# Gathers of a mixture layer moved into the attention layer behind it, a smaller ring of exponentials, and another order of an attention opening

## The chip, the cores and the metric

One core of a Trainium2 chip runs the whole program. The metric is device time in microseconds of one execution; a kernel's time is the median of its runs.

## The reference

Eight layers run one after another on a residual stream x of 8 batches x 512 tokens x 256 features (float32). In the kernel they are called L0x, L0f, L1x, L1f, L2x, L2f, L3x, L3f. Each adds its result of a normalized x to x:

```python
x = x + _L0_xcond_ref(_layernorm(x), ctx, ctx, tau, delta, ...)   # L0x: attention over ctx, 16 heads of 16
x = x + _L0_ffn_ref(_layernorm(x), ...)
x = x + _L1_xcond_ref(ctx, _layernorm(x), ...)
x = x + _L1_ffn_ref(_layernorm(x), ...)                            # L1f: 16 experts, two for each token
x = x + _L2_xcond_ref(_layernorm(x), ctx, ctx, tau, delta, ...)   # L2x: attention over ctx, 16 heads of 16
x = x + _L2_ffn_ref(_layernorm(x), ...)                            # L2f: masked self-attention
...
# L1f: out[t] = w0[t] * y[expert0(t), t] + w1[t] * y[expert1(t), t] (+ biases)
# L0x, L2x: softmax((q k^T * tau + delta) / 4) v Wo + bo; q from x, k and v from ctx
```

## The kernel before

X (the stream) stays in SBUF as 32 tiles of 128 tokens, 4 to a batch. Every layer is a class with one method for each engine (`sync` for SP's DMA queue, `tensor`, `vector`, `scalar`, `gpsimd`). Each engine runs the layers' programs in order, written out by hand, and waits on semaphores. Nothing is scheduled by the machine: the order of the code on an engine is the order of the work. All layers share one memory block, the arena, and a layer begins when `layer_done` has been counted up by DVE at the end of the layer before.

**L1f (`TopTwo`).** Tokens are sorted by expert into 80 tiles, each tile goes through its expert, and SP writes the 80 results to `scr_y` in DRAM (semaphores `y_out`). Then POOL issues, for each batch, 8 indirect DMAs (2 experts x 4 tiles, L2119) that gather a batch's rows into `Y[b % 2]`, two batches deep; DVE waits for a batch's 8, adds each tile with its weight to X (L2233 and L2239, one `scalar_tensor_tensor` a tile, 8 a batch) and counts `x_up`, on which POOL's gather of the batch after next waits. After the eighth batch DVE counts `layer_done`.

**L0x, L2x (`Attention`, not grouped), L2f (`Attention`, grouped).** An opening makes the projections of batches 0 and 1, then a main loop runs over 8 batches x 16 heads x 4 tiles. HEAD is the order of the opening's pieces on TensorE and ACT, for each of the two batches: `xt` (transposes of the normalized x), `q`, `k`, `v` (projections), two pieces of each. A piece runs on TensorE, and ACT copies it out of PSUM; TensorE's piece n waits for ACT's copy of piece n-2. ACT starts its copies when DVE has counted `ready`, which stands behind the statistics of batches 0 and 1, the normalization of batch 0 (L201) and two memsets of V. Behind batch 0's copies ACT fills the constant rows of all keys, `edges` (L691), and then copies batch 1's pieces. POOL computes the power for each normalization (L211), splits q and k into bf16 parts (L798 to L804; DVE does so for k of batch 0, L869 to L871) and adds the bias to v (L813). DVE, once it has normalized batch 1 (which needs `xn` free of batch 0's transposes) and split k, fills the constant rows of the queries (L918, L921). SP stores the parts to DRAM and loads them back as stacked operands (L455 to L466).

In the main loop TensorE runs for each tile a "maxima" matmul two chunks ahead (a chunk is 4 heads, 16 tiles; L558) and a scores matmul (L588). DVE reduces each maxima tile (L943), ACT takes the exponential of each scores tile (L736) into PT, and TensorE multiplies one key tile of the four heads of the chunk before with V (L604, `values`) at the second tile of each head. PT holds two chunks, 8 heads x 4 tiles = 32 tiles; the first exponential of a chunk waits until `values` of the chunk two before is done (`o_ps`, counted once a chunk).

Of the kernel before, what the change touches and what calls it, by code (L numbers as in the profile page):

```python
# [19 lines left out]
P = 128  # L20
# [45 lines left out]
def build(nc, A, out):  # L66
    ctx = ExitStack()
    with ctx:
# [162 lines left out]
        class Attention:  # L231
# [48 lines left out]
            def __init__(self, n, index, nth, grouped):  # L280
                self.n, self.index, self.grouped = n, index, grouped
                self.nth = nth
                g = Arena().get
# [11 lines left out]
                self.PT = [g([P, T, S]) for _ in range(2 * HJ)]  # L295
# [6 lines left out]
                self.bof, self.bor = (self.PT[6][0:3, t, 0:D] for t in range(2))  # L302
                self.bop = self.PT[6][0:3, 2:4, :].rearrange("p a b -> p (a b)")[:, 0:3 * D]
                self.bopb = self.PT[7][0:3, 0, 0:D // 2].bitcast(BF16)
# [17 lines left out]
                else:  # L322
# [4 lines left out]
                    self.tauq, self.qb = g([P, B]), g([P, KD, B])  # L327
                s = lambda k: sem(n + "_" + k)
                self.norm = Norm(TURNS.get(n, 0), 0)
# [8 lines left out]
            def count(self):  # L338
# [17 lines left out]
                for b in range(2):  # L356
                    for kind, r in self.HEAD[2 * g:]:
                        add(kind, b, r)
# [3 lines left out]
                for b in range(B + 1):  # L362
                    for n in range(H):
# [8 lines left out]
                        "s_exp": B * H * T, "o_ps": B * HT, "o_cp": B * HT, "side_ps": len(order),  # L372
# [135 lines left out]
            def tensor(self, pe):  # L508
# [4 lines left out]
                for b in range(2):  # L513
                    for kind, r in self.HEAD[2 * g:]:
                        self.side_tensor(pe, kind, b, r)
# [75 lines left out]
            def values(self, pe, b, i, k):  # L591
# [10 lines left out]
                for j in range(HJ):  # L602
                    h = HJ * i + j
                    ins = pe.matmul(psB[HP * j:HP * j + HP, 2, :], self.V[b % 2][:, k, h * VH:h * VH + HP],  # L604
                                    self.PT[h % (2 * HJ)][:, k, :], start=(k == 0), stop=(k == T - 1),
# [9 lines left out]
                if k == T - 1:  # L615
                    ins.then_inc(self.o_ps, 1)
# [62 lines left out]
            def scalar(self, a):  # L679
# [6 lines left out]
                for b in range(2):  # L686
                    for kind, r in self.HEAD[2 * g:]:
                        self.side_scalar(a, kind, b, r)
# [40 lines left out]
            def exp(self, a, b, h, k):  # L729
                n = (b * H + h) * T + k  # L730
                if k == 0 and h % HJ == 0:
                    c = b * HT + h // HJ
                    if c >= 2:
                        a.wait_ge(self.o_ps, self.base["o_ps"] + c - 1)
                a.wait_ge(self.s_ps, self.base["s_ps"] + n + 1)
                a.activation(self.PT[h % (2 * HJ)][:, k, :], psS[:, n % self.NB, :], ACT.Exp).then_inc(self.s_exp, 1)  # L736

            def heads(self, a, b, i):
                c = b * HT + i
                a.wait_ge(self.o_ps, self.base["o_ps"] + c + 1)  # L740
# [42 lines left out]
            def gpsimd(self, q):  # L783
# [23 lines left out]
                def spread_values(b):  # L807

                    if b >= 2:
                        q.wait_ge(self.o_ps, base["o_ps"] + (b - 1) * HT)  # L810
# [7 lines left out]
                if not self.grouped:  # L818
                    self.norm.gpsimd(q, 0)
                    self.norm.gpsimd(q, 1)  # L820
                q.wait_ge(self.ready, base["ready"] + 1)
                q.wait_ge(self.late_in, base["late_in"] + self.N_L)
                for b in range(2):
# [3 lines left out]
                    spread_values(b)  # L827
                for b in range(B - 2):
# [4 lines left out]
                    parts(b + 2, "q")  # L833
                    parts(b + 2, "k")
# [3 lines left out]
            def vector(self, v):  # L838
# [8 lines left out]
                else:  # L847
                    self.norm.stats(v, ch, 0)
# [5 lines left out]
                    ch.link(v.memset(self.V[0], 0.0))  # L854
                    self.norm.stats(v, ch, 1)
# [18 lines left out]
                for i in range(2):  # L874
# [5 lines left out]
                    self.negated(v, ch, 0, i)  # L880
                late = []
                for b in range(B + 1):
                    for n in range(H):
                        i, j = n // HJ, n % HJ
                        to, ti = self.ahead(b, i)
                        run = b < B and to < B
                        if g and run and j == 0:
                            self.queries(v, to, ti)
                        for q in range(T):
# [6 lines left out]
                            if b + 2 < B and not g and n == 0:  # L896
# [2022 lines left out]
```

## Time and profile before

| what | us |
|---|---|
| median of 3 runs (3735.68 to 3741.7) | 3738.47 |
| the profiled execution, its own time | 3736.97 |
| its span in the trace | 3735.2 |
| stretch of L1f's gathers and adds, from the first gather (1548.58) to L2x's first load (1635.13) | 86.6 |
| L2x from its first load to the first DVE reduction of its main loop (1710.60) | 75.5 |

Times in the trace count from the span's start. PE is TensorE, PEld its weight loads, DVE VectorE, ACT ScalarE, POOL GpSimd, SPq the DMA queue of SyncE. A row of the timeline gives start, length, engine, line, operation, what it writes and reads, shape and count, and in brackets how long the engine had been idle and what ended that.

### The profile page before, as it was taken

How to read it: one execution, taken by the hardware profiler on the slowest of the kernel's cores; microseconds unless marked ns; L12 is line 12 of the kernel's file. 1: busy time of each engine (PE TensorE's matmuls, PEld its weight loads, DVE VectorE, ACT ScalarE, POOL GpSimd, SP SyncE). 2: the span in 40 equal slices, each digit the busy share in tenths (PEclk: the TensorE clock that was granted, in tenths of full speed). 3: DMA queues.
4: the chain of work that ended last, by engine and by line, in shares of the span. 5: the costliest groups of instructions: out<-in, count | busy, mean ns of one | idle time of the engine just before them, and what ended most of it. 6: DMA issues, size and time to landing. Idle time of an engine off the chain costs nothing.

```text
span 3735.2 us, 45165 instructions
## 1 busy us (share of the span) xinstructions
PE 3001.6 (80%) x14840; PEld 1577.4 (42%) x14841; DVE 2160.4 (58%) x4708; ACT 1654.0 (44%) x3038; POOL 739.1 (20%) x984
## 2 busy tenths in 40 slices
PE   5999996890976777428999993579999887798998
PEld 2333332440865645213334333424434335665555
DVE  6777775579253645347777754366666644553223
ACT  2766665477221133125666660246656651221221
POOL 3232210000010633453222200122122101003003
PEclk8999998995976599758999996779999997799999
DMA  4323220012012223323322211122222201222113
GB/s 124 92 72 89 75 66 30 0 74 96 15 40 97 84 89 95 90 93 82 97 67 75 85 26 37 51 79 64 82 74 59 61 19 48 90 113 78 40 40 106
DMA packets 179385, 260.68 MB, mean 70 GB/s; under 512 B 26665, under 2 KB 145746, under 8 KB 178546
## 3 DMA queue, kind: packets, MB, share of 16 engines
q1 hardware_dynamic: 165618, 221.37, 19.6%
q0 software_dynamic: 13568, 36.72, 3.2%
q8 instruction: 117, 1.92, 0.2%
q14 instruction: 82, 0.67, 0.1%
HBM read 169.81 MB, written 87.39 MB: 69 GB/s over the span
## 4 chain that ended last, share of the span: by engine, by line
PE 65%; DVE 14%; ACT 8%; issue 5%; POOL 5%; DMA 2%; SPq 1%; DVEq 0%; POOLq 0%; ACTq 0%
PE psB L604 9%; PE psS L588 8%; PE psB L558 6%; PE psS L2463 4%; PE psB L645 3%; DVE arena L943 3%; ACT arena L736 3%; PE psS L1973 2%; DVE arena L1727 2%; PE psB L2484 2%; PE psS L645 2%; PE psS L1221 2%; PE psS L1503 2%; POOL arena L2119 2%; PE psS L558 2%
## 5 line engine op out<-in xcount | busy, mean ns | idle before, releaser
L736 ACT ACTIVATE arena<-psS 128x512 f32<-128x512 f32 x1536 | 874.6, 600 | 583.5 <-PE psS L588 577.0
L943 DVE TENSOR_REDUCE arena<-psB 128x1 f32<-128x512 f32 x1196 | 794.9, 686 | 337.6 <-PE psB L558 328.4
L588 PE MATMUL psS<-arena 103*128 103x512 bf16 x1536 | 590.5, 387 | 33.4 <-ACT arena L736 24.7
L558 PE MATMUL psB<-arena 101*128 101x512 bf16 x1196 | 479.0, 402 | 71.9 <-ACT arena L727 41.9
L604 PE MATMUL psB<-arena 128*32 128x512 f32 x3072 | 415.5, 615 | 4.7 <-ACT arena L736 4.7
L943 DVE TENSOR_REDUCE arena<-psS 128x1 f32<-128x512 f32 x340 | 233.3, 686 | 88.1 <-PE psS L558 85.6
L558 PEld LDWEIGHTS psB<-arena 101*128 101x128 bf16 x1196 | 117.9, 99 | 345.1 <-DVE arena L943 198.7
L588 PEld LDWEIGHTS psS<-arena 103*128 103x128 bf16 x1536 | 150.1, 99 | 225.1 <-ACT arena L736 143.0
L798 POOL TENSOR_TENSOR arena<-arena 128x256 bf16<-128x256 f32 x180 | 112.7, 658 | 625.2 <-ACT arena L773 593.8
L211 POOL TENSOR_TENSOR rstd<-lnA,nhalf 128x4 f32<-128x4 f32 x48 | 48.9, 1018 | 849.8 <-DVE lnA L168 607.6
L2463 PE MATMUL psS<-arena 128*128 x312 | 146.3, 612 | 22.1 <-ACT arena L2561 21.9
L558 PE MATMUL psS<-arena 101*128 101x512 bf16 x340 | 134.7, 396 | 12.6 <-DMA arena<-scr_k 8.9
L1727 DVE TENSOR_REDUCE arena<-arena 128x1 f32<-128x1024 f32 x96 | 116.3, 1214 | 44.8 <-ACT arena L1600 43.9
L2713 DVE TENSOR_TENSOR arena<-arena,psS 128x512 f32<-128x512 f32 x39 | 26.8, 688 | 191.0 <-ACT arena L2569 191.0
L645 PE MATMUL psB<-xnT,arena 128*128 128x512 f32 x168 | 90.6, 666 | 46.1 <-ACT xnT L763 25.3
L604 PEld LDWEIGHTS psB<-arena 128*32 128x32 f32 x3072 | 61.3, 108 | 147.6 <-issue 141.0
L1973 PE MATMUL psS<-arena 128*128 x320 | 92.0, 412 | 31.2 <-issue 30.2
L1570 PE MATMUL psS<-arena 128*128 128x256 f32 x192 | 44.2, 394 | 89.8 <-DVE arena L1794 89.8
L813 POOL TENSOR_TENSOR arena<-arena 128x256 f32<-128x256 f32 x96 | 58.2, 637 | 277.3 <-PE psS L612 182.2
L800 POOL TENSOR_TENSOR arena<-arena 128x256 f32<-128x256 f32 x180 | 112.8, 659 | 0.0
L637 PE MATMUL psB<-ident,xn 128*128 128x128 f32 x64 | 11.5, 310 | 124.0 <-DVE xn L201 122.5
L804 POOL TENSOR_TENSOR arena<-arena 128x256 bf16<-128x256 f32 x180 | 110.4, 645 | 3.5
(526 smaller groups left out, 5263.6 us busy)
## 6 DMA issues: line engine op xcount, KB each, us to landing
scr_q<-arena SPq DMA_DIRECT2D x48, 384.0 KB, 2.9
scr_k<-arena SPq DMA_DIRECT2D x48, 384.0 KB, 4.0
arena<-scr_q SPq DMA_DIRECT2D x96, 192.0 KB, 2.9
arena<-scr_q SPq DMA_DIRECT2D x288, 64.0 KB, 2.8
arena<-scr_k SPq DMA_DIRECT2D x96, 192.0 KB, 3.2
arena<-scr_k SPq DMA_DIRECT2D x288, 64.0 KB, 3.0
scr_y<-arena SPq DMA_DIRECT2D x119, 128.0 KB, 1.7
arena<-in_ctxT SPq DMA_DIRECT2D x16, 512.0 KB, 3.9
```

The lines of the kernel that those rows point to most:

```text
L558: pe.matmul(self.MB[m % len(self.MB)], self.QS[0:MAXROW, h, t * P:(t + 1) * P], self.KS[0:MAXROW, h, :], start=True, stop=True).then_inc(s ...
L588: pe.matmul(psS[:, n % self.NB, :], self.KS[0:self.USED, h, k * P:(k + 1) * P], self.QS[0:self.USED, h, :], start=True, stop=True).then_in ...
L604: ins = pe.matmul(psB[HP * j:HP * j + HP, 2, :], self.V[b % 2][:, k, h * VH:h * VH + HP], self.PT[h % (2 * HJ)][:, k, :], start=(k == 0), ...
L645: ins = pe.matmul(to, w[:, k, r * P:(r + 1) * P], x[:, k, :], start=(k == 0), stop=(k == KD - 1))
L736: a.activation(self.PT[h % (2 * HJ)][:, k, :], psS[:, n % self.NB, :], ACT.Exp).then_inc(self.s_exp, 1)
L798: q.tensor_tensor(to[1][:, k, c], f32[:, k, c], to[0][:, k, c], ALU.subtract)
L800: ins = q.tensor_tensor(f32[:, k, c], f32[:, k, c], to[0][:, k, c], ALU.subtract)
L804: ins = q.tensor_tensor(to[2][:, k, c], f32[:, k, c], to[1][:, k, c], ALU.subtract)
L943: v.tensor_reduce(self.nm[:, t, h:h + 1], self.MB[m % len(self.MB)], AXX, ALU.max, negate=True).then_inc(self.a_max, 1)
L1727: return v.tensor_reduce(self.mc[:, col, i:i + 1], src, AXX, ALU.max, apply_absolute_value=True)
L1973: ins = pe.matmul(psS[:, q % 2, 0:2 * I1], self.xgT[q % 2][:, k * P:(k + 1) * P], self.gu[:, bass.ds(e * KD + k, 1), :].rearrange("p a f - ...
L2463: ins = pe.matmul(self.banks(i)[:, c, :], self.xgT[i % 2][:, k * P:(k + 1) * P], w[:, bass.ds(e * KD + (KD + k), 1), :].rearrange("p a f - ...
```

## The change

Four things are edited.

1. L1f's gathers and adds leave L1f. `gather(q, b)` (POOL, 8 indirect DMAs) and `add(v, b, c, t)` (DVE, one tile) become methods of L1f that L2x calls as its `prior`. L1f's DVE ends when `y_out` is complete. In L2x POOL issues gather 0, the power of batch 0, gather 1, the power of batch 1; after the opening's parts gathers 2 and 3; and in loop iteration b gather b+4 between the parts of q and k. DVE adds batch 0 ahead of its statistics, batch 1 ahead of its, batch 2 ahead of the main loop, and in loop iteration b batch b+3, one tile at the start of each of the heads 8 to 15.
2. PT becomes a ring of 24 tiles (`place` gives each exponential a slot; slots of a key tile come free when `values` of it is done). `o_ps` is counted at each key tile; the exponentials of tiles 0 and 2 of each head wait on it.
3. The freed memory keeps L1f's `w`, `row` and `Y` alive at the arena's end (TAIL).
4. In L0x and L2x batch 0's opening runs in the order FIRST (k, k, v, v, xt, xt, q, q).

```diff
+            RING = 6 * T
+            FIRST = ("k", 0), ("k", 1), ("v", 0), ("v", 1), ("xt", 0), ("xt", 1), ("q", 0), ("q", 1)
...
-                self.PT = [g([P, T, S]) for _ in range(2 * HJ)]
+                self.ring = g([P, self.RING, S])
...
+            def opening(self, b):
+                return self.HEAD[2:] if self.grouped else self.HEAD if b else self.FIRST
+            def place(self):
+                free, self.slot, self.freed = [(k, 0) for k in range(self.RING)], {}, {}
+                for c in range(B * HT):
+                    for j in range(HJ):
+                        for k in range(T):
+                            self.slot[c, j, k], self.freed[c, j, k] = free.pop(0)
+                            if k == 1 and c:
+                                free += [(self.slot[c - 1, h, j], (c - 1) * T + j + 1) for h in range(HJ)]
...
-                if k == T - 1:
-                    ins.then_inc(self.o_ps, 1)
+                ins.then_inc(self.o_ps, 1)
...
-                if k == 0 and h % HJ == 0:
-                    c = b * HT + h // HJ
-                    if c >= 2:
-                        a.wait_ge(self.o_ps, self.base["o_ps"] + c - 1)
+                if k == 0 or k == 2:
+                    last = max(self.freed[at], self.freed[at[0], at[1], k + 1])
+                    if last:
+                        a.wait_ge(self.o_ps, self.base["o_ps"] + last)
...
-                    self.norm.gpsimd(q, 0)
-                    self.norm.gpsimd(q, 1)
+                    for b in range(2):
+                        if self.prior:
+                            self.prior.gather(q, b)
+                        self.norm.gpsimd(q, b)
...
+                if self.prior:
+                    for b in (2, 3):
+                        self.prior.gather(q, b)
...
                     parts(b + 2, "q")
+                    if self.prior and b + 4 < B:
+                        self.prior.gather(q, b + 4)
                     parts(b + 2, "k")
...
+                    self.added(v, 0)
                     self.norm.stats(v, ch, 0)
...
+                    self.added(v, 1)
                     self.norm.stats(v, ch, 1)
...
+                self.added(v, 2)
                 late = []
...
+                        if self.prior and b + 3 < B and n >= H // 2:
+                            self.prior.add(v, b + 3, (n - H // 2) // T, n % T)
...
+            def added(self, v, b):
+                if self.prior:
+                    for c in range(2):
+                        for t in range(T):
+                            self.prior.add(v, b, c, t)
+                    v.wait_ge(self.prior.x_up, B + b + 1)
...
+            def gather(self, q, b):
+                if b >= 2:
+                    q.wait_ge(self.x_up, B + b - 1)
+                for c in range(2):
+                    for t in range(T):
+                        n = b * T + t
+                        q.indirect_dma_start(self.Y[b % 2][:, c, t, :], None, scr_y, ...)
+            def add(self, v, b, c, t):
+                n = b * T + t
+                if c == 0 and t == 0:
+                    v.wait_ge(self.gath[b % 2], 16 * 2 * T * (b // 2 + 1))
+                if c == 1 and t == 0:
+                    v.wait_ge(self.x_half, b + 1)
+                ins = v.scalar_tensor_tensor(out=X[:, n, :], in0=self.Y[b % 2][:, c, t, :], ...)
...
-                for b in range(B):
-                    v.wait_ge(self.gath[b % 2], 16 * 2 * T * (b // 2 + 1))
...
-                v.wait_ge(self.x_up, 2 * B)
+                v.wait_ge(self.x_up, B)
+                for u in range(2):
+                    v.wait_ge(self.y_out[u], 16 * NT // 2)
                 v.sem_inc(layer_done, 1)
```

## Rows read from the trace of the kernel before

**Rows 1.** Busy time by stretch: window, length, engines (instructions), granted PE clock, DMA.

```profile
1548.00:1635.00 87.00, 0.00 (x0) 0.00 (x0) 26.71 (x64) 0.00 (x0) 62.08 (x64) 0.50 0.33 97
...
1776.00:1842.00 66.00, 63.83 (x342) 25.52 (x339) 48.36 (x93) 44.02 (x83) 17.85 (x29) 1.00 0.26 75
```

**Rows 2.** Timeline of L1f's gathers and adds, first and last batch.

```profile
1548.58 0.94 POOL L2119 DMA_INDIRECT arena<-scr_y,arena  x1 [21.81 <-DMA scr_y<-arena]
...
1557.33 0.95 POOL L2119 DMA_INDIRECT arena<-scr_y,arena  x1 [0.30 <-issue]
...
1560.10 1.67 DVE L2233 SCALAR_TENSOR_TENSOR X<-arena,X 128x256 f32<-128x256 f32 x4 [17.72 <-DMA arena<-scr_y,arena]
...
1561.80 1.67 DVE L2239 SCALAR_TENSOR_TENSOR X<-arena,X 128x256 f32<-128x256 f32 x4
...
1633.37 1.67 DVE L2239 SCALAR_TENSOR_TENSOR X<-arena,X 128x256 f32<-128x256 f32 x4
```

**Rows 3.** Timeline of L2x's opening up to the signal ready.

```profile
1635.13 0.34 SPq L405 DMA_DIRECT2D arena<-in_L2x_wq  x1
...
1639.88 1.41 DVE L159 BATCH_NORM_STATS2 bst<-X 128x6 f32<-128x256 f32 x4 [4.83 <-DMA arena<-in_L2x_wk]
...
1642.28 1.09 POOL L211 TENSOR_TENSOR rstd<-lnA,nhalf 128x4 f32<-128x4 f32 x1 [12.43 <-DVE lnA L168]
...
1646.10 1.41 DVE L159 BATCH_NORM_STATS2 bst<-X 128x6 f32<-128x256 f32 x4
...
1650.03 0.58 ACT L763 COPY xnT<-psB 128x512 f32<-128x512 f32 x1 [104.10 <-DVE arena L858]
```

**Rows 4.** Timeline of L2x's opening behind ready, up to the main loop.

```profile
1650.06 1.05 DVE L201 TENSOR_SCALAR xn<-X,lnA,rstd 128x256 f32<-128x256 f32 x3
...
1651.03 0.41 DVE L862 TENSOR_SCALAR arena<-arena 8x512 f32<-8x512 f32 x1
...
1651.25 3.75 PE L645 MATMUL psB<-xnT,arena 128*128 128x512 f32 x4 [4.30 <-ACT xnT L763]
...
1653.23 0.68 DVE L866 TENSOR_TENSOR arena<-arena 8x512 bf16<-8x512 f32 x1
...
1657.53 1.88 PE L645 MATMUL psB<-arena 128*128 128x512 f32 x4
...
1657.73 1.45 ACT L773 ACTIVATE arena<-psS,arena 128x512 bf16<-128x512 f32 x2 [1.24 <-PE psS L645]
...
1662.55 1.48 DVE L869 TENSOR_TENSOR arena<-arena 128x1024 bf16<-128x1024 f32 x1 [8.64 <-ACT arena L773]
...
1665.32 7.11 ACT L691 ACTIVATE arena<-ident,arena 32x8192 bf16<-32x8192 f32 x1
...
1682.37 0.30 SPq L466 DMA_DIRECT2D arena<-scr_d  x1
...
1685.96 0.60 PE L558 MATMUL psB<-arena 101*128 101x512 bf16 x2
...
1695.67 2.42 POOL L813 TENSOR_TENSOR arena<-arena 128x256 f32<-128x256 f32 x4
...
1710.60 0.69 DVE L943 TENSOR_REDUCE arena<-psS 128x1 f32<-128x512 f32 x1 [3.68 <-PE psS L558]
```

**Rows 5.** Timeline of the main loop, a chunk's first exponential, which has two waits.

```profile
1784.21 0.38 PE L588 MATMUL psS<-arena 103*128 103x512 bf16 x1
...
1784.62 0.60 ACT L736 ACTIVATE arena<-psS 128x512 f32<-128x512 f32 x1 [0.19 <-PE psS L588]
```

**Rows 6.** Line L736, the exponentials: who waited for them (us, times).

```profile
  PEld psS L588: 143.0, 258
  PE psS L588: 24.7, 60
```

**Rows 7.** Line L2090, L1f's scatters beside a busy DVE: ns min/median/max.

```profile
L2090 POOL DMA_INDIRECT scr_r<-arena x64: 956/960/2225, 1212.4 to 1312.5; - x64
```

More of the change, by code:

```diff
@@ L294, in __init__ @@
                 self.Vst = g([P, T, D])
-                self.PT = [g([P, T, S]) for _ in range(2 * HJ)]
+                self.ring = g([P, self.RING, S])
+                self.PT = [self.ring[:, T * k:T * k + T, :] for k in range(self.RING // T)]
                 self.nm = g([P, T, H])
@@ L327, in __init__ @@
                     self.tauq, self.qb = g([P, B]), g([P, KD, B])
+                assert not prior or ar.at <= prior.TAIL, ar.at
                 s = lambda k: sem(n + "_" + k)
+                self.place()
                 self.norm = Norm(TURNS.get(n, 0), 0)
@@ L356, in count @@
                 for b in range(2):
-                    for kind, r in self.HEAD[2 * g:]:
+                    for kind, r in self.opening(b):
                         add(kind, b, r)
@@ L513, in tensor @@
                 for b in range(2):
-                    for kind, r in self.HEAD[2 * g:]:
+                    for kind, r in self.opening(b):
                         self.side_tensor(pe, kind, b, r)
@@ L604, in values @@
                     ins = pe.matmul(psB[HP * j:HP * j + HP, 2, :], self.V[b % 2][:, k, h * VH:h * VH + HP],
[L605 removed]
+                                    self.ring[:, self.slot[b * HT + i, j, k], :], start=(k == 0), stop=(k == T - 1),
                                     skip_group_check=True)
@@ L686, in scalar @@
                 for b in range(2):
-                    for kind, r in self.HEAD[2 * g:]:
+                    for kind, r in self.opening(b):
                         self.side_scalar(a, kind, b, r)
@@ L896, in vector @@
                             if b + 2 < B and not g and n == 0:
+                                if self.prior and q == 0:
+                                    v.wait_ge(self.prior.x_up, B + b + 3)
                                 self.norm.stats_part(v, ch, b + 2, q)
@@ L1854, in __init__ @@
                 self.e, self.w1, self.w2 = g([P, T]), g([P, T]), g([P, T])
-                self.w = [g([P, B * T]) for _ in range(2)]
                 self.M = [g([P, B * T, E1]) for _ in range(2)]
@@ L1866, in __init__ @@
                 self.cap = [g([P, B * T], U32) for _ in range(2)]
-                self.row = [g([P, B * T], U32) for _ in range(2)]
                 self.nt, self.end, self.one16 = (g([P, E1]) for _ in range(3))
@@ L1881, in __init__ @@
                 self.yx = [g([P, D]) for _ in range(2)]
+                assert ar.at <= self.TAIL, ar.at
+                ar.at = self.TAIL
+                self.w = [g([P, B * T]) for _ in range(2)]
+                self.row = [g([P, B * T], U32) for _ in range(2)]
                 self.Y = [g([P, 2, T, D]) for _ in range(2)]
@@ L2783, in sort @@
                     v.tensor_copy(self.te, self.tef).then_inc(self.slot_ok, 1)
-        layers = [Attention("L0x", 0, 0, False), QuantFFN("L0f", 1), Windowed("L1x", 2, 0), TopTwo("L1f", 3),
-                  Attention("L2x", 4, 1, False), Attention("L2f", 5, 2, True), Windowed("L3x", 6, 1), TopOne("L3f", 7)]
+        first, quant, near = Attention("L0x", 0, 0, False), QuantFFN("L0f", 1), Windowed("L1x", 2, 0)
+        routed = TopTwo("L1f", 3)
+        layers = [first, quant, near, routed, Attention("L2x", 4, 1, False, prior=routed), Attention("L2f", 5, 2, True), Windowed("L3x", 6, 1), TopOne("L3f", 7)]
         block = ctx.enter_context(nc.Block())
```

56 lines of the change are left out of this document (24 added, 32 removed).

## The prediction

> **What bounds the kernel now.** I read the busy times by stretch first, then the timeline of the stretch that stands out, then the opening behind it step by step. In the main loop of L2x TensorE is busy 63.8 of 66 us at full clock, DVE 48.4, ACT 44.0, POOL 17.9: TensorE is the bound there, and DVE has 17.6 us to spare [rows 1]. In the 87 us before L2x, TensorE and ACT do nothing at all, DVE works 27 us, POOL 62 [rows 1]. The timeline shows why: POOL issues 64 gathers one after another, each 0.95 us and 0.30 us apart, so a batch's first gather to the DVE add that needs all eight takes 1560.10 - 1548.58 = 11.52 us, and the eight adds take 3.37 us [rows 2]. From one gather to the next is 1.25 us, 64 of them are 80 us, and they set that stretch. Nothing of L2x starts before the last add (1635.04).
>
> The opening of L2x then depends on one signal, ready. ACT's first copy comes at 1650.03, and its wait was ended by DVE's memset [rows 3]. Behind it the reader is to see two chains that end almost together: TensorE and ACT in turn up to the first maxima matmul (1685.96), and DVE's split of k (1662.55) and, behind it, its fill of the constant rows, which lets SP load the stacks (last issue 1682.37) [rows 4].
>
> **Gathers.** Time to ready, counted from the same first gather (1548.58). Before: 1650.03 - 1548.58 = 101.45 us. After, in the order of POOL's and DVE's code:
> - POOL now waits for DVE's layer_done too: a hop as from the last add's end (1635.04) to SP's first issue (1635.13), 0.1.
> - Gather 0 to landing 11.52, its adds 3.37, the new wait on x_up 0.1 [rows 2].
> - Statistics of batch 0 up to POOL's power: 1642.28 - 1639.88 = 2.40; the power 1.09 [rows 3].
> - Gather 1 stands behind that power in POOL's code, so it cannot run while batch 0 is added: gap 0.3, landing 11.52, adds 3.37, x_up 0.1. DVE's scaling, normalization and memset of batch 0 (between 1642.28 and 1646.10 before [rows 3]) lie beside it and cost nothing.
> - Statistics of batch 1, memsets, ready: 1650.03 - 1646.10 = 3.93 [rows 3].
>
> The sum is 0.1 + 15.0 + 2.4 + 1.1 + 15.3 + 3.9 = 37.8 us, so ready comes 101.45 - 37.8 = **63.6 us earlier**. The weights' loads (4.83 us of waiting before [rows 3]) now lie beside gather 0. They share DMA engines with it; the whole load took less than half of gather 0's 11.5 us, so I allow 0 to 2 us.
>
> Batch 2 stands between DVE's first two chunks of maxima and the main loop. POOL comes free for gather 2 when it has spread v of batch 1: 1695.67 + 2.42 = 1698.09, which is ready + 48.1 [rows 4]; add 0.3 + 11.52 + 3.37 + 0.1 and DVE goes on at ready + 63.4. Before, its first reduction of the loop came at ready + 60.6 (1710.60), after 3.68 us of idling. Late by 2.8; the reordered opening (below) may let POOL off 0.9 earlier. TensorE has three maxima banks and three tiles of work in them, but DVE sets the pace of the loop's first heads, so I charge **+2.5** (bounds 0 and 6). Gather 3 keeps POOL until about ready + 69, ahead of the power of batch 2, which DVE reaches at about the same time: nothing more. Gathers 4 to 7 lie in the 48 us of each 66 in which POOL is idle [rows 1]; between the parts of q and of k they push the parts of k by up to 10 us, and SP stores these a batch later.
>
> The 40 adds in the loop (batches 3 to 7, 1.67 us for four [rows 2]) are 17 us of DVE work, 3.4 a batch against 17.6 spare. Hidden they cost 0, all on the path 17. TensorE may be three maxima tiles ahead of DVE, but some of the heads 8 to 15 also hold residual adds and head scalings; nearest to hidden: **+2**.
>
> **The order k, v, xt, q.** TensorE can now project k of batch 0 while it waits for ready, so those two pieces leave the chain; before, the transposes did. Estimated from ready, by [rows 4]: ACT copies k (1.45); TensorE's v, slow as q was behind the long idling (3.75, the second piece I put at 2.6 between that and 1.88); two transposes and copies of 0.58 [rows 3], partly side by side, 1.6; q two pieces of up to 1.88, its copy 1.4: about 14.5 to the start of the key-row fill, before 15.3 (1665.32). Fill 7.11 and batch 1 follow as before: -0.8 at the first maxima. The other chain is longer: DVE's normalization of batch 1 waits for transposes that now come at about ready + 9.2; with 1.4 for it (1.05 for three of four tiles) and 2.9 for delta's splits (1651.03 to 1653.91) the split of k begins at ready + 13.5 instead of 12.5 (1662.55), and fill and stacks move +1.0. The stacks had 3.6 us from last issue to first use (1682.37 to 1685.96), of which a DMA takes most. The later of both: **+0.2** in L2x, **+0.4** in L0x, whose opening has the same code without gathers; bounds -1 and +2 each.
>
> **The ring.** It removes 8 tiles and must not make ACT wait. A slot is reused 8 tiles after the head in which its key tile's `values` was issued: the lag between `values` and the exponential that overwrites is about 7 tiles, before 3 at a chunk's start. So there is no new stall. ACT gets two waits a head instead of one in four heads, some 640 more in three layers. The trace has such a case: a chunk's first exponential, with two waits, begins 0.03 us after its scores matmul ends (1784.59 to 1784.62) [rows 5]. I take 0. Upper bound: TensorE waits for exponentials 318 times of 1536 [rows 6]; a fifth of 640 at the whole 0.03 us is 4 us. The finer counting of `o_ps` adds no instruction.
>
> **Sum.** -63.6 + 2.5 + 2 + 0.2 + 0.4 + 0 = -58.5 us. The profiled execution took 3736.97, so 3678.5; it lay 1.5 us under the median of the runs, so the forecast is **3680**.
>
> **Rivals.**
> - *POOL is slowed beside DVE.* Before, the gathers ran beside an almost idle DVE. Now gather 1 lies beside DVE's normalization and memset, gather 2 beside its reductions. L1f's scatters beside a busy DVE took 0.96 in the median but up to 2.23 us [rows 7]. If all 16 gathers of 1 and 2 took 2.2 instead of 0.95, 20 us of the gain go: 3700; a few of them only: 3684. For: the row's maximum. Against: its median. The Trainium skill ("SBUF — State Buffer", section "SBUF: two separate sides") says that DVE in a two-port mode locks GpSimd out of the port through which it writes descriptors, so that such DMAs seem to stand still; by that rule gather 1 would wait for each such DVE instruction, and the median in [rows 7] bears it out only now and then. Chance of 3692 or more by this or the next: 0.13.
> - *The adds are paid in full.* DVE at a head's start delays the maxima that TensorE needs; 17 in place of 2: 3695. Against it, DVE's spare time [rows 1].
> - *More is gained.* Both delays of +2.5 and +2 vanish: 3675.5; v runs warm and the stacks come 1 us earlier in each opening instead of later: 3673 and, with two warm pieces of v (2.6 us) off each chain, 3668: below 3670 0.08.
> - *Slower than before.* ACT's waits: if each of the 640 delayed its exponential and TensorE with it by more than 58.5/640 = 91 ns, the gain is gone; at 0.15 us the time is 3680 + 96 = 3776. For: every exponential lies between two scores matmuls that share two banks. Against: 0.03 us at a double wait [rows 5], and TensorE waits for ACT at one exponential in five. 0.02.
> - *It does nothing:* gathers would have to be hidden already. TensorE idles through them [rows 1]; 0.01.
>
> **Chances and range.** My forecast, 3670 to 3692, has 0.76; more gain 0.08; slowed POOL or paid adds 0.13; no change 0.01; slower 0.02. 0.2% of this time is 7.5 us, about what a measurement can tell from no change. Faster 0.97, same 0.01, slower 0.02. The range 3667 to 3697 reaches to the gain of 3668 and to the adds in full (3695), and leaves out the far ends of slowed POOL (3700 and both together).
>
> **What would show it.** The stretch without TensorE between L1f and L2x shrinks from about 100 us to about 38, with two projections of k in it. ready (ACT's first copy) comes 37 to 39 us after the first gather; gather 1 starts behind POOL's power, not behind gather 0. DVE's adds of batch 2 end about 2 us after the loop's first maxima are ready. The loop's batches keep their length within 0.5 us. The key-row fill comes 14 to 15 us behind ready, the first maxima about 36. I am wrong if a gather takes well over 1.25 us beside DVE, if the loop's batches grow by microseconds, or if the opening waits for another signal than ready.

## The result and the profile after

The changed kernel takes 3704.46 us (median of 4 runs, 3700.52 to 3707.36) against 3737.07 of the kernel before beside it (4 runs, 3735.26 to 3741.7): ratio 0.9915, 95% interval 0.9901 to 0.9928. It is 32.6 us faster, where 58.5 were forecast, and lies above the range of 3667 to 3697. The profiled execution took 3700.52 with a span of 3698.7: 36.4 us less than before, by stretch as follows. "Loop" is from a layer's first exponential to its last.

| stretch | before | after | difference | forecast |
|---|---|---|---|---|
| start to L0x's first exponential | 89.7 | 92.4 | +2.7 | +0.4 |
| L0x's loop | 522.0 | 523.6 | +1.6 | 0 |
| to the first gather | 936.9 | 937.0 | +0.1 | 0 |
| first gather to ready | 101.45 | 39.5 | -62.0 | -63.6 |
| ready to the first maxima | 35.9 | 39.3 | +3.4 | +0.2 |
| first maxima to L2x's first exponential | 25.1 | 26.4 | +1.4 | +2.5 |
| L2x's loop | 522.0 | 534.8 | +12.8 | +2 |
| to L2f's first exponential | 236.8 | 236.6 | -0.2 | 0 |
| L2f's loop | 605.5 | 607.8 | +2.3 | 0 |
| from there to the end | 659.8 | 661.3 | +1.5 | 0 |

The last stretch has no edit in it, and in the runs below it lies between 655.9 and 664.6; its 1.5 us can't be told from that spread. Nor can the size of L2f's 2.3: six kernels with this same L2f run its loop in 605.8 to 610.8, three with the old one in 605.2 to 605.7.

First the busy times of the changed kernel by stretch, the gathers' remainder and a batch of the loop, columns as in [rows 1]:

```profile
1553.00:1592.00 39.00, 6.58 (x8) 2.52 (x8) 15.79 (x53) 0.00 (x0) 17.38 (x18) 0.54 0.34 98
1728.00:1794.00 66.00, 62.09 (x328) 24.47 (x330) 53.61 (x98) 42.38 (x80) 26.26 (x37) 1.00 0.33 89
```

The 87 us of [rows 1] have become 39, with two projections of k in them. But in 66 us of the loop TensorE is busy for 62.1 where it was 63.8: it waits more. The exponentials of L2x, before and after, show by their first and last start how long the loop is:

```profile
L736 ACT ACTIVATE arena<-psS x512: 570/597/672, 1711.0 to 2233.0; 128x512 f32<-128x512 f32 x171
```
```profile
L757 ACT ACTIVATE arena<-psS x512: 571/598/667, 1658.2 to 2193.0; 128x512 f32<-128x512 f32 x171
```

Next the timeline of the changed kernel's opening of L2x, which answers to [rows 2 to 4]:

```profile
1552.96 0.94 POOL L2168 DMA_INDIRECT arena<-scr_y,arena  x1 [21.99 <-DVEq L2294]
...
1566.31 3.38 DVE L2179 SCALAR_TENSOR_TENSOR X<-arena,X 128x256 f32<-128x256 f32 x8 [19.74 <-DMA arena<-scr_y,arena]
...
1572.12 1.08 POOL L211 TENSOR_TENSOR rstd<-lnA,nhalf 128x4 f32<-128x4 f32 x1 [9.45 <-DVE lnA L168]
...
1573.36 1.01 POOL L2168 DMA_INDIRECT arena<-scr_y,arena  x1 [0.15 <-issue]
...
1585.09 3.38 DVE L2179 SCALAR_TENSOR_TENSOR X<-arena,X 128x256 f32<-128x256 f32 x8 [9.11 <-DMA arena<-scr_y,arena]
...
1592.44 1.27 ACT L794 ACTIVATE arena<-psB,arena 128x512 bf16<-128x512 f32 x2 [42.31 <-DVE arena L888]
...
1607.62 7.11 ACT L711 ACTIVATE arena<-ident,arena 32x8192 bf16<-32x8192 f32 x1
...
1617.18 1.46 SPq L465 DMA_DIRECT2D scr_k<-arena  x2
...
1618.68 0.94 SPq L434 DMA_DIRECT2D arena<-in_ctxT  x1
...
1624.76 1.96 PE L665 MATMUL psB<-arena 128*128 128x512 f32 x4 [3.10 <-DMA arena<-in_ctxT]
...
1631.73 0.60 PE L579 MATMUL psB<-arena 101*128 101x512 bf16 x2
...
1654.35 3.38 DVE L2179 SCALAR_TENSOR_TENSOR X<-arena,X 128x256 f32<-128x256 f32 x8 [2.04 <-DMA arena<-scr_y,arena]
...
1657.82 0.69 DVE L986 TENSOR_REDUCE arena<-psS 128x1 f32<-128x512 f32 x1
```

The two gathers, the power between them and ready stand in the forecast's order. At 1618.68 SP issues the load of batch 1's context, behind its stores of batch 0's parts (L465), 26.2 us after ready (before 21.8: 1671.86), and TensorE waits 3.10 us for it. The batch-2 adds end at 1657.73, just ahead of DVE's first reduction of the loop. The chain of work that ended last has these transfers in it, start and length:

```profile
1561.72 4.49 DMA arena<-scr_y,arena
...
1618.68 5.94 DMA arena<-in_ctxT
...
1652.17 4.86 DMA arena<-scr_d
```

The last landing of gather 0 took 4.49 us beside the weight loads, that of gather 1 2.74.

Last, the timeline of the changed kernel's loop, batch 1, where heads 12 and 13 grow (POOL's split of k, and DVE's rounding of the maxima to bf16, two small instructions a chunk):

```profile
1774.54 2.41 POOL L819 TENSOR_TENSOR arena<-arena 128x256 bf16<-128x256 f32 x4
1775.24 4.12 DVE L997 CAST arena<-arena 128x16 bf16<-128x16 f32 x1
1776.92 2.40 POOL L821 TENSOR_TENSOR arena<-arena 128x256 f32<-128x256 f32 x4
...
1779.39 0.18 DVE L998 TENSOR_TENSOR arena<-arena 128x16 bf16<-128x16 f32 x1
...
1779.72 0.38 PE L648 MATMUL psB<-identb,arena 128*128 128x128 bf16 x4
```

In the kernel before, the same copy, 1.25 us after the start of POOL's split (1822.00), is this one:

```profile
1823.25 0.60 DVE L954 CAST arena<-arena 128x16 bf16<-128x16 f32 x1
```

In the changed kernel the copy lasts 4.12 us. It begins 0.70 us after POOL's split and ends with POOL's second run of four subtractions (L821); below, such a copy is called held. DVE's next reductions, and with them TensorE's maxima, stand behind it. In batches 1 to 3 heads 12 and 13 together take 1.9 to 2.0 us longer than before, in batch 0, where not the copy but the subtraction behind it (L998) is held, for 4.14 us, they take 5.8 longer; batches 4 and 5, in which no gather is issued, don't have it.

### The profile page after: what moved, and what is told of

It reads as the page before. It is cut to its first block, busy times and chain, and to the rows that moved or that the text cites. A ratio compares the mean times of both kernels' runs of the same rounds, so it can differ in the third digit from the quotient of the medians.

```text
span 3698.7 us, 45811 instructions
## 1 busy us (share of the span) xinstructions
PE 3009.6 (81%) x14840; PEld 1579.9 (43%) x14841; DVE 2173.9 (59%) x4708; ACT 1655.6 (45%) x3038; POOL 738.4 (20%) x984
## 4 chain that ended last, share of the span: by engine, by line
PE 65%; DVE 15%; ACT 8%; issue 5%; POOL 4%; DMA 2%; SPq 1%; ACTq 0%; DVEq 0%; POOLq 0%
PE psB L625 9%; PE psS L609 8%; PE psB L579 6%; PE psS L2513 4%; DVE arena L986 3%; ACT arena L757 3%; PE psB L665 3%; PE psS L2019 2%; DVE arena L1770 2%; PE psB L2534 2%; PE psS L1264 2%; PE psS L1546 2%; ACT arena L794 2%; PE psS L665 2%; PE psS L579 2%
## 5 line engine op out<-in xcount | busy, mean ns | idle before, releaser
L794 ACT ACTIVATE arena<-psB,arena 128x512 bf16<-128x512 f32 x116 | 78.0, 727 | 81.9 <-DVE arena L888 42.3
L821 POOL TENSOR_TENSOR arena<-arena 128x256 f32<-128x256 f32 x180 | 109.9, 641 | 0.0
```

Source lines behind the costliest of these rows:

```text
L794: ins = a.activation(to, src, ACT.Identity, bias=bias, scale=scale)
```

## The experiments

Theories after the result: (A) L2x's loop grows because the gather stands ahead of POOL's split of k; (B) the opening is late because of the new order and SP's queue behind it; (C) ACT's extra waits make each batch 0.3 us longer. Rivals: the adds in the loop, paid by DVE, for A; the gathers' share of the DMA engines for B; noise for C.

### Gather behind the split

```diff
-                    if self.prior and b + 4 < B:
-                        self.prior.gather(q, b + 4)
                     parts(b + 2, "k")
+                    if self.prior and b + 4 < B:
+                        self.prior.gather(q, b + 4)
```

> In the loop POOL issues the gather of batch b+4 behind the split of k instead of ahead of it; nothing else differs from the changed kernel (3704.5). Theory (collision): the gather pushed the split of k by 10 us onto the end of a chunk, where DVE's two small copies of the maxima (0.2 us each) wait about 4 us for POOL. Then heads 12 and 13 of batches 0 to 3 of L2x lose their 5.8 + 3 x 2.0 us: L2x's loop goes from 534.8 to about 523, the time to about 3693. Rival (the adds themselves, one a head on DVE, or the gathered data's share of the DMA engines): the loop stays at 533 to 535 us and the time at 3703 to 3706, since adds and gathers are as many as before.

Measured: 3691.81 us (3688.12 to 3694.14), ratio 0.9883 [0.9865, 0.9901] to the kernel before; by the two ratios some 12 us less than the changed kernel. Exponentials of L2x, then the same place in batch 1, of this kernel:

```profile
L757 ACT ACTIVATE arena<-psS x512: 571/598/667, 1659.4 to 2183.8; 128x512 f32<-128x512 f32 x171
```
```profile
1770.40 2.42 POOL L819 TENSOR_TENSOR arena<-arena 128x256 bf16<-128x256 f32 x4 [9.64 <-ACT arena L794]
1771.58 0.67 DVE L997 CAST arena<-arena 128x16 bf16<-128x16 f32 x1
```

The loop falls from 534.8 to 524.4, with all 40 adds still in it; the copy lasts 0.67. The adds aren't the cause, the gather's place is.

### The old order

```diff
-                return self.HEAD[2:] if self.grouped else self.HEAD if b else self.FIRST
+                return self.HEAD[2:] if self.grouped else self.HEAD
```

> Batch 0's opening in L0x and L2x goes back to xt, q, k, v; gathers, ring and adds stay as in the changed kernel. Theory (the new order costs): k of batch 1 no longer waits for its context, which SP loads behind the later stores of the parts; L0x's loop begins at 89.7 to 90.2 instead of 92.4 us, and from ready to the first maxima L2x takes about 36 instead of 39.3 us; the time falls by 5 to 6 us to about 3699. Rival (the order gains as it was meant to, and the late start has another cause, such as the gathers' share of the DMA engines): L0x's loop still begins at 92 us or later, the time rises.

Measured: 3699.92 (3695.69 to 3703.62), 0.9905 [0.9885, 0.9925]. L0x begins at 89.87 (after 92.44, before 89.72), and L2x's first exponential comes 102.3 us after the first gather instead of 105.2. By this the new order cost 2.6 and 2.9 us; kernels with the changed kernel's opening of L0x begin its loop at 91.4 to 92.4, so about 1 us of that is spread. The loop of L2x grew to 537.5, which gives most of the gain in L2x back. Heads 0 and 1 of batch 0 take 6.94 and 3.82 instead of 3.95 and 2.14, since the opening now ends before gather 2 and its adds do; but heads 12 and 13 of that batch take 4.7 less, as its subtraction is held for 1.8 us only, so that batch 0 stays as it was (68.1, after 68.4). What grew are batches 1 and 2 (73.0 and 72.7, after 71.4 and 71.3); why isn't shown.

### The new order, context first

```diff
-                parts(0)
-                context(1)
+                if not g:
+                    context(1)
+                parts(0)
+                if g:
+                    context(1)
```

> The new order stays, but SP issues the load of batch 1's context ahead of the stores of batch 0's parts, not behind them (in L0x and L2x). Theory (the late context alone makes the new order cost): TensorE's waits of 2.5 and 3.1 us for the context go; L0x's loop begins at about 90 instead of 92.4, L2x's first maxima come about 36.3 instead of 39.3 us behind ready; the time falls by about 5 us to 3699. Rival (the stacks behind DVE's later fill are the limit anyway): the wait for the context goes, but the first maxima come no more than 1 us earlier; the time stays within 2 us.

Measured: 3695.81 (3693.56 to 3698.13), 0.9898 [0.988, 0.9915]. L0x begins at 88.73, 1.0 us before the kernel before. The timeline of this kernel's opening of L2x:

```profile
1601.93 0.36 SPq L434 DMA_DIRECT2D arena<-in_ctxT  x1
...
1612.87 1.46 SPq L465 DMA_DIRECT2D scr_k<-arena  x2
...
1616.94 1.99 PE L668 MATMUL psB<-arena 128*128 128x512 f32 x4
...
1623.93 0.60 PE L582 MATMUL psB<-arena 101*128 101x512 bf16 x2
```

TensorE no longer waits for the context, and the first maxima come 74.2 us after the first gather (1549.71), 4.6 us sooner than in the changed kernel. So it was SP's queue, not the order on TensorE. Whether the new order, with the load ahead, also beats the old one by the 0.8 us that the prediction had for that chain is not shown: from ready to the first maxima this kernel takes 34.8 us, the combined kernel below with the same order 35.9, the kernel before 35.9, and L0x begins at 88.73 here and at 89.86 there. The adds of batch 2 show here too (7.20 and 3.82 in heads 0 and 1; loop 536.2).

### The waits alone, in the kernel before

```diff
-                if k == 0 and h % HJ == 0:
+                if k == 0 or k == 2:
                     c = b * HT + h // HJ
                     if c >= 2:
```

> The kernel before with ACT's wait on the values count at tiles 0 and 2 of each head instead of once a chunk; the count waited for is the old one, already reached, so that only the instructions are added, some 670 in three layers. Theory (ACT's waits are what lengthens each batch of all three attention layers by 0.2 to 0.5 us): L0x's loop grows by 1 to 2 us, L2f's by about 2, the time by about 5. Rival (the ring's slots, or the count at each key tile on TensorE): all three loops keep their lengths to 0.3 us and the time stays at that of before.

Measured: 3749.36 (3742.2 to 3755.7, 5 runs), 1.0044 [1.0029, 1.0059]. Busy times of batch 1 of L2x, from its first exponential to that of batch 2, in this kernel and in the kernel before:

```profile
1776.58:1846.05 69.47, 67.06 (x358) 27.12 (x356) 50.66 (x98) 46.15 (x86) 17.84 (x29) 1.00 0.28 78
```
```profile
1774.87:1844.05 69.18, 67.01 (x358) 27.05 (x356) 50.58 (x98) 46.11 (x87) 17.85 (x29) 1.00 0.28 78
```

The waits, all on counts already reached, make a batch 0.29 us longer, as in the changed kernel (69.2 to 69.5). The loops are 524.0, 524.8 and 607.0 against 522.0, 522.0 and 605.5: +6.3 us in three layers, +5.2 in the span. L2f's 1.5 lie within its spread; the two other loops show the waits. It also settles the adds: 524.8 without them and 524.4 with them in the first experiment, so where no copy is held they cost nothing. The median rose by more than the profiled span did, by 15; where the rest lies no profile here shows.

### One wait a head

```diff
-                if k == 0 or k == 2:
-                    last = max(self.freed[at], self.freed[at[0], at[1], k + 1])
+                if k == 0:
+                    last = max(self.freed[at[0], at[1], t] for t in range(T))
```

> The changed kernel with one wait a head on the values count (tile 0) instead of two; the four slots of a head come free by one and the same count, so that the wait at tile 2 says nothing new. Theory (each wait instruction of ACT lengthens the tight heads by 0.06 us): a full batch of L0x and L2x goes from 69.5 to 69.2 to 69.4 us, each of the three loops loses 1 us or more, the time 3 to 5 us. Rival (the ring's order of slots or the finer count): 69.5 us stays, the time within 2 us.

Measured: 3691.61 (3689.37 to 3701.4), 0.989 [0.987, 0.9911]. Batches of 69.4 instead of 69.5, L0x's loop 521.8. The time fell by more than the waits explain (by the ratios some 9 us, where 3 to 5 were expected), since L2x's loop is 526.5. Batch 0 takes 63.6 instead of 68.4, as its subtraction is held for 1.2 us instead of 4.14; and of batches 1 to 3 the copy is held in 2 and 3 only. In batch 1 it began 0.65 us after the split instead of 0.70 and wasn't held. So what matters is not the gather as such but where the split falls beside DVE's copy; here 0.05 us went with it.

### Both gathers ahead of the powers

```diff
-                    for b in range(2):
-                        if self.prior:
-                            self.prior.gather(q, b)
-                        self.norm.gpsimd(q, b)
+                    if self.prior:
+                        for b in range(2):
+                            self.prior.gather(q, b)
+                    for b in range(2):
+                        self.norm.gpsimd(q, b)
```

> The changed kernel with gathers 0 and 1 both ahead of POOL's powers of batches 0 and 1. Theory (the power of batch 0 holds gather 1 back): gather 1 lands about 10 us earlier, ready comes 30 to 31 instead of 39.5 us after the first gather; the opening behind it moves along, so that the time falls by 8 to 9 us to 3696. Rival (ready hangs on the gathered data's landing and on the weights' loads, which share the DMA engines): ready gains under 4 us.

Measured: 3687.71 (3683.14 to 3693.49), 0.9867 [0.985, 0.9884]. ready comes 30.9 us after the first gather (1582.21 - 1551.33) instead of 39.5, and the first exponential 96.7 instead of 105.2. The prediction's serial sum of two gathers was right, and this takes 8.5 us out of it: the 16 gathers run on at 1.25 us each while DVE adds batch 0. By the ratios the time fell by some 18 us, where 8 to 9 were expected. L2x's loop is 3.9 shorter too (530.9): batch 0 takes 63.1, its subtraction held for 1.2 us only, and batch 1 72.8. Where the rest lies its profile doesn't show.

### Combined

The edits of the first, third, fifth and sixth experiment together, with gather 2 between the two powers.

> The changed kernel with five edits: the gather of batch b+4 behind the split of k, the context of batch 1 ahead of the stores, one wait a head, gathers 0 and 1 ahead of the powers, and gather 2 between the two powers. If the costs found so far are separate and add up: loop of L2x -10.4, openings -3.7 in L0x and -3.4 in L2x, ready -9, the wait for gather 2 (3 us once the context is early) gone, waits -3 in all: 3704.5 - 29 = about 3676. If they hide each other, 3682 or more.

Measured: 3673.05 (3670.32 to 3678.6), 0.9829 [0.9813, 0.9846]. L0x begins at 89.86, the first exponential of L2x comes 93.8 us after the first gather, and the loop is back:

```profile
L760 ACT ACTIVATE arena<-psS x512: 570/598/666, 1644.5 to 2166.5; 128x512 f32<-128x512 f32 x171
```

522.0 us, with the gathers and adds in it and nothing held. The total came out 3 us below the sum of the single gains (3676).

### A delay in place of the gather

The kernel before, ten powers of 128x4 between POOL's splits of q and k (in batches 0 to 3 of L2x), as long as a gather of 8:

```diff
                     parts(b + 2, "q")
+                    if self.n == "L2x" and b < 4:
+                        for c in range(10):
+                            q.tensor_tensor(delay[:, c * T:c * T + T], iota[:, 1:1 + T], nhalf[:, 0:T], ALU.pow)
                     parts(b + 2, "k")
```

> The kernel before with ten more small powers on POOL (about 10 us, written to a tile of their own) between the split of q and the split of k in batches 0 to 3 of L2x's loop; gathers and adds stay in L1f. Theory (the late split of k meets DVE's copies of the maxima): heads 12 and 13 of these four batches grow as in the changed kernel, L2x's loop from 522.0 to 530 to 534 us, the others keep theirs, time 3742 to 3746. Rival (adds, waits or gathered data lengthen those heads): the loop stays at 522 to 523.

Measured: 3735.04 (3727.86 to 3741.27), 1.0 [0.9989, 1.0012], loop 522.2. The timeline of this kernel and of the kernel before:

```profile
1810.64 9.80 POOL L837 TENSOR_TENSOR delay<-iota,nhalf 128x4 f32<-128x4 f32 x10
...
1820.57 2.42 POOL L799 TENSOR_TENSOR arena<-arena 128x256 bf16<-128x256 f32 x4
```
```profile
1822.00 2.42 POOL L798 TENSOR_TENSOR arena<-arena 128x256 bf16<-128x256 f32 x4 [9.89 <-ACT arena L773]
```

The loop stayed where the rival had it, yet that doesn't speak for the adds or the gathered data: POOL idles for 9.89 us ahead of the split anyway, and the delay fitted in. The theory of a split pushed by 10 us was wrong. The gather too lies in that idle time; it makes the split start only 0.4 to 0.5 us later in the batch (47.9 to 48.0 us against 47.5 in batches without a gather).

### The delay, up to 0.8 us longer

```diff
+                    if self.n == "L2x":
+                        for c in range(10):
+                            q.tensor_tensor(delay[:, c * T:c * T + T], iota[:, 1:1 + T], nhalf[:, 0:T], ALU.pow)
+                        if b:
+                            late = (240, 272, 288, 304, 336)[b - 1]
+                            q.tensor_tensor(delay[:, 40:].bitcast(BF16)[:, 0:late], iota[:, 0:late], iota[:, 0:late], ALU.mult)
                     parts(b + 2, "k")
```

> The kernel before, no gather and no add in its loop, with POOL's split of k in L2x shifted by a delay of its own: ten powers that fill its idle time and, in batches 1 to 5, one product of 128x240, x272, x288, x304 and x336 elements, about 0.57, 0.64, 0.67, 0.71 and 0.79 us, behind them. The split then starts about 47.60, 47.67, 47.70, 47.74 and 47.82 us into the batch, and DVE's copy of the maxima, at 48.41, falls 0.20, 0.13, 0.10, 0.06 and about 0 us behind the start of the split's second instruction. Theory (the copy is held until POOL has done its second four instructions when it begins about 0.1 us behind the start of one of POOL's): in at least one of batches 1 to 5, likeliest 2 or 3, the copy lasts about 4 us and heads 12 and 13 grow by about 2 us together, and in the others, it lasts 0.6. Rival (only the gathers or the adds of the loop make it so): all five copies last 0.6 to 1.3 us and the loop 522 to 523. The time says little: 3735 to 3745 by either.

Measured: 3742.45 (3739.97 to 3748.15), 1.0016 [1.0006, 1.0026]. The timeline of this kernel, batch 1, and its exponentials:

```profile
1821.37 0.59 POOL L840 TENSOR_TENSOR delay<-iota 128x240 bf16<-128x240 f32 x1
...
1821.91 2.42 POOL L799 TENSOR_TENSOR arena<-arena 128x256 bf16<-128x256 f32 x4
...
1822.78 3.95 DVE L961 CAST arena<-arena 128x16 bf16<-128x16 f32 x1
1824.29 2.42 POOL L801 TENSOR_TENSOR arena<-arena 128x256 f32<-128x256 f32 x4
...
1826.77 0.17 DVE L962 TENSOR_TENSOR arena<-arena 128x16 bf16<-128x16 f32 x1
```
```profile
L737 ACT ACTIVATE arena<-psS x512: 571/598/666, 1710.5 to 2238.1; 128x512 f32<-128x512 f32 x171
```

With no gather and no add in the loop, a split that starts 0.4 to 0.5 us later has all five copies held, 3.95 to 4.10 us, and the loop grows to 527.6. That shows that the place of the split alone holds DVE, without any gather or add. All five were held, where the theory had one at least, likeliest two or three: the narrow alignment of 0.1 us falls. And a batch grows by 1.0 to 1.2 us, not by the 2 expected, where in the changed kernel batches 1 to 3 are 1.8 to 1.9 longer than without a hold. There an add stands right behind the held copy (1779.49) and ahead of DVE's next reduction; that it costs the other 0.7 us is likely, and not tested.

### Gather and a gap

```diff
                         self.prior.gather(q, b + 4)
+                        q.tensor_tensor(delay[:, 0:96], iota[:, 0:96], iota[:, 0:96], ALU.mult)
                     parts(b + 2, "k")
```

> The changed kernel, gathers where it has them, with one product of 128x96 elements (about 0.25 us) behind each gather in L2x's loop. It shifts POOL's split of k to about 48.2 us into the batch, so that DVE's copy, at 48.66, falls in the middle of the split's first instruction, 0.4 us behind its start. Theory (only the alignment to about 0.1 us decides): no copy of 4 us in batches 1 to 3, heads 12 of them back from 5.0 to about 3.6 us, L2x's loop 524 to 528 in place of 534.8, the time 3692 to 3698. Rival (a split of k that a gather has made late holds DVE wherever it falls): the copies still last 4 us and the loop 533 to 536, the time about 3704.

Measured: 3696.58 (3694.98 to 3699.69), 0.9891 [0.9875, 0.9908], loop 526.9. Both expectations are partly wrong. Timeline of batch 1, held, and of batch 3, not held:

```profile
1771.98 2.41 POOL L820 TENSOR_TENSOR arena<-arena 128x256 bf16<-128x256 f32 x4
1772.35 3.86 DVE L999 CAST arena<-arena 128x16 bf16<-128x16 f32 x1
...
1914.13 2.61 POOL L820 TENSOR_TENSOR arena<-arena 128x256 bf16<-128x256 f32 x4
1914.59 0.23 DVE L999 CAST arena<-arena 128x16 bf16<-128x16 f32 x1
```

The time and the loop are those of the theory, yet batches 1 and 2 are still held, at 0.37 and 0.45 us. Batch 0 gave back most (68.4 to 62.9 us): its copy came 0.58 us ahead of the split instead of 0.26, and the subtraction behind it took 0.55 us instead of 4.14.

Over all 13 kernels, batches 0 to 5 of L0x and L2x (156 copies), by the time from the split's start to the copy's:

| copy begins, us after the split | copies | held | longest of those not held |
|---|---|---|---|
| 0.2 to 0.6 before it | 6 | 0 | 0.68 |
| 0.37 to 0.65 | 6 | 2 (3.86, 3.77) | 0.66 |
| 0.70 to 0.86 | 19 | 19 (3.95 to 4.12) | - |
| 1.18 to 1.25 | 125 | 0 | 0.67 |

The table counts copies alone: behind the six that begin ahead of the split, the subtraction took 4.14 us in the changed kernel and 0.55 to 1.8 in the five others. No copy began between 0.86 and 1.18 or later than 1.25, so what happens there isn't known. The 125 are not undisturbed either: they end with POOL's third instruction, where copies of this shape with no POOL subtraction beside them take 0.17 to 0.24.

### Ready ahead of the gathers' adds

The combined kernel; `ready` stood behind the adds and statistics of batches 0 and 1, which only the queries need. DVE's split of k also moves, ahead of the normalization of batch 1.

```diff
-                    self.added(v, 0)
-                    self.norm.stats(v, ch, 0)
                     ch.link(v.tensor_scalar(self.tauq, cols[:, 0:B], DH ** -0.5, None, ALU.mult))
...
                     ins.then_inc(self.ready, 1)
+                    self.added(v, 0)
+                    self.norm.stats(v, ch, 0)
+                    self.norm.apply(v, 0)
+                    self.added(v, 1)
+                    self.norm.stats(v, ch, 1)
+                    split_k()
```

> The combined kernel, with one more edit: DVE sends ready as soon as its scalings and its two memsets are done, ahead of the adds and statistics of batches 0 and 1, and splits k of batch 0 ahead of the normalization of batch 1. In the combined kernel ready came 31.0 us after the first gather, while the two projections of k had been done since 9 us after it. Theory (ready still sets the opening): ACT copies k and TensorE projects v beside the gathers; the key-row fill then waits for the queries of batch 0 alone (normalization 1573.4, transposes, q, ACT's copies: about 1582 in place of 1597.0), and the first exponential of L2x comes 78 to 83 us after the first gather in place of 93.8; L0x, without gathers, begins 4 to 8 us earlier than 89.9. Together about 3655 us (3648 to 3663). Rival (another chain stands close behind: the gathers of batch 1, POOL's split of q, DVE's fill of the constant rows, or the stack loads): less than 8 us gained, 3665 to 3673, with the first exponential later than 88 us after the first gather.

Measured: 3659.35 (3651.68 to 3665.82), 0.9796 [0.9777, 0.9815], the fastest here, by the ratios some 44 us under the changed kernel and 12 under the combined one. The timeline:

```profile
1541.11 0.95 POOL L2178 DMA_INDIRECT arena<-scr_y,arena  x1 [21.28 <-DVEq L2304]
...
1551.89 1.27 ACT L797 ACTIVATE arena<-psB,arena 128x512 bf16<-128x512 f32 x2 [13.61 <-PE psB L668]
...
1574.33 7.11 ACT L714 ACTIVATE arena<-ident,arena 32x8192 bf16<-32x8192 f32 x1
...
1598.35 0.59 PE L582 MATMUL psB<-arena 101*128 101x512 bf16 x2 [2.66 <-DMA arena<-scr_d]
```

ACT now waits for TensorE's k and not for DVE, 10.8 us after the first gather; the fill starts at 33.2 (after: 54.7), the first maxima at 57.2 (after: 78.8), the first exponential at 83.9, 0.9 later than the latest that the theory gave; L0x begins at 82.15. The last wait ahead of the maxima is now that for the stacks. What each of the two moves gave wasn't told apart.

## Why the prediction was wrong

The mechanism, the serial gathers taken off the path, was right. What failed are terms of the sum: four were too small, a fifth was too large by 1.1; with the 1.5 us of the last stretch they make the 22 us between -58.5 and -36.4.

- **Adds in the loop, +2; measured +12.8 for the loop.** The adds by themselves cost 0 (524.4 with them, 524.8 without). About 2.4 us are ACT's waits. 10.4 us are the step on gathers 4 to 7: "between the parts of q and of k they push the parts of k by up to 10 us, and SP stores these a batch later". The sign of being wrong that I had named, batches longer by microseconds, came: 71.3 to 71.4 in batches 1 to 3 instead of 69.2. The push was only 0.4 to 0.5 us, since POOL idled there, and the late store cost nothing that showed. What I left out is DVE: the split now falls beside DVE's copy of the maxima, and DVE waits 4 us for POOL; 4.9 of the 10.4 us are batch 0's, the rest batches 1 to 3. I had looked for POOL slowed by DVE (its gathers took 0.94 to 1.05 us, so that rival fell, as did the one of adds paid in full) and not for DVE held by POOL. The trace of the kernel before had signs of both: four subtractions of POOL (L800, at 1661.72) took 4.38 us beside DVE's split of k instead of 2.42, and DVE's copies beside POOL's split 0.60 instead of 0.17.
- **The ring, "I take 0"; measured about +4 in L0x and L2x.** In L0x's, L2x's and L2f's loops 1.6, 2.4 and 2.3 us; the last is within the spread of L2f's loop, and the other two reach the bound of 4 that was meant for three layers. The 0.03 us of [rows 5] is the distance between two instructions of different engines, not the price of a wait on an engine whose work comes one after the other; a batch got 28 waits more, 0.29 us, so about 10 ns each in the mean; with 12 more it was still 0.2 us longer. The rival that ends slower than before would have needed 91.
- **The new order, +0.2 and +0.4; measured +3.4 and +2.7.** "Fill 7.11 and batch 1 follow as before" failed: SP loads the context of batch 1 behind the stores of batch 0's parts, and POOL's split of q, on which they wait, had moved behind k and v. I counted TensorE, ACT and DVE and left SP's queue out. With the load ahead L0x begins at 88.7 and 89.9 us in two kernels, before at 89.7: the cost is gone, a gain isn't shown.
- **First gather to ready, 37.8; measured 39.5.** Every step came in its order. The 1.7 us are gather 0's last landing beside the weight loads, 4.49 instead of 2.74, within the 0 to 2 us that I had allowed and then set at 0. My reason for that, that the whole load takes less than half of gather 0's 11.5 us, was a misreading: 4.83 us was DVE's wait for the first weights, and the DMA engines' busy share before was 0.56 from 1635 to 1640 and still 0.53 from 1640 to 1645.
- **Adds of batch 2, +2.5; measured +1.4,** of another cause: the opening was 3 us late, so these adds just ended in time, and what stands last is a stack load, 4.86 us to land (the last one before took 3.56) beside gather 2. In the second and third experiment, where the opening is earlier, the adds do show, 4.7 to 4.9 us in heads 0 and 1.

For the hold of DVE the Trainium skill ("SBUF — State Buffer", section "SBUF: two separate sides") has a rule: DVE with two SBUF inputs (against a GpSimd instruction that reads SBUF) or in a two-port mode and GpSimd share a port pair as a lock, and whichever starts first has it for the whole instruction. If the copy is of these kinds, it would by that alone wait for at most one of POOL's 0.6 us instructions. The 125 copies that end with POOL's third instruction agree with that. The 19 held copies in the table waited until the eighth instruction of the split had ended, so there the measurement decides. How DVE loses its turn that long stays open, as does why 4 of the 6 copies at 0.37 to 0.65 us went through.

## What to carry to other kernels

Work that is put into an engine's idle time still moves what stands behind it by a little, and where that neighbour shares something with another engine, a shift of half a microsecond can cost more than the work: look at what the other engines do in the same microsecond, and put new work behind the piece that others meet. When a piece changes its place in an opening, follow it through every queue, the DMA queue too, since a load behind a store waits for whoever makes the stored data. And look at what a signal really stands for: moving ready ahead of adds that its first users didn't need, and with it the split of k, gave some 12 us on top of all repairs of the change.

## What the runs showed of the hardware that was not expected

- A DVE copy of 128x16 elements that begins 0.70 to 0.86 us after POOL's run of 128x256 subtractions lasts 3.95 to 4.12 us (19 of 19); at 1.18 to 1.25 us it took 0.60 to 0.67 (125 of 125), and with no such run beside it 0.17 to 0.24.
- 28 added waits in a batch of ACT's program, on counts already reached, made a batch of 69.2 us 0.3 us longer (69.18 to 69.47).
- The last of eight gathers, 1.25 us from one issue to the next, landed 2.7 us after its issue alone and 4.49 beside the weight loads.
